# The sum behind a branch flag: a 128x1 matmul and a compare from PSUM in place of a GpSimd all-reduce over partitions

## The chip, the cores and the metric

One Trainium2 chip, all 8 NeuronCores. Each core runs the same program on its own four of the 32 batch elements; nothing is exchanged between cores. The metric is the device time of one execution in microseconds, taken at the slowest core.

## What is computed

The reference chains two graph layers on `x` (32 x 256 x 128) with an integer adjacency matrix `adj` (32 x 256 x 256). The first layer is an attention layer with a value projection for each of four edge codes; the second has two hops of graph attention. Both end in a feed-forward block with layer norms.

```
q = (src @ Wq + bq), k = (src @ Wk + bk)            # 8 heads of 16
attn = softmax(q @ k.T / sqrt(16), axis=-1)
for r in range(4):                                  # codes 0..3 of the edges
    v_r = src @ Wv[r] + bv[r]
    out = out + (attn * (adj_matrix == r)) @ v_r
x = _ln(src + out @ Wo + bo, g1, beta1)
x = _ln(x + gelu(x @ W1 + b1) @ W2 + b2, g2, beta2)
# second layer, twice:
Wh = h @ W;  e = leaky_relu(Wh @ a1 + (Wh @ a2).T, 0.2)
h = softmax(where(adj > 0, e, -9e15), axis=1) @ Wh
# then residual, layer norm, relu feed-forward, layer norm
```

The adjacency that is drawn holds only 0 and 1. The kernel must still be right for other codes, so it tests at run time whether any code outside 0 and 1 occurs, and takes one of two copies of its main program: `program(True)` does the work for the other codes too, `program(False)` leaves it out.

## The kernel before

The kernel is written per engine, with explicit semaphores. Each engine executes its list in the order written, so a wait holds everything that is written behind it on that engine. The work of a core is four batch elements b = 0..3.

**Ahead of the branch.** SyncE issues the loads. TensorE makes q and k of element 0 in plain form (`make_early`), and q and k of elements 0 to 2 in an order by feature (`make_qk`). ScalarE and GpSimd split each of those into three bf16 parts (`first_part`, `split_first`, `second_part`, `split_second`). SyncE writes the parts to a DRAM scratch (`stack_out`, L213) and reads them back as tiles `q_st`, `k_st` with up to 96 rows (`stack_in`, L225 and L227, six transfers, and for b > 0 a seventh, L233, which copies three rows of ones). `stack_in(b)` waits on SyncE for the write of `stack_out(b)`, and SyncE's list is: out 0, in 0, out 1, first half of the late weights (L238), in 1, out 2, second half (L241), in 2, out 3, in 3.

For element 0 alone the scores are also computed early in two sweeps, `scores_early(0, 0, j)` and `scores_early(0, 1, j)` for j = 0, 1 (L561), and VectorE takes their row maxima (`reduce_max`, L841), four units from the first sweep and four from the second.

**The flag.** VectorE clamps the adjacency to int8 `codes` (L1004). ScalarE squares (code - 0.5) over the 2048 codes of each partition and accumulates them into `odd_sum` (L482): 0.25 each where all codes are 0 or 1, thus exactly 512. GpSimd takes the maximum over partitions (`partition_all_reduce`, L325), VectorE compares it with 512 (L1012). Both TensorE and VectorE then load the flag into a register and branch (L814 and L1014). Ahead of its load TensorE runs 8 filler matmuls (`keep_busy`, L516). ScalarE, GpSimd and SyncE do not branch.

**Behind the branch.** GpSimd, after the all-reduce, does `split_max(0)`: five short steps that negate the row maxima of element 0 and split them in three bf16 parts (L287 to L297). TensorE turns them (`turn_max(0)`, L589, the first work of `program(False)`), ScalarE copies them out (L378), TensorE makes q and k of element 3 (L533), and goes on to `scores_t(0, u)`: transposed scores from `k_st`, `q_st` of element 0 (L611) with the maxima added by a second matmul (L615). Between them stand the value projections of elements 2 and 3 (L547). Then come `scores(1, u)` (L578), which need `q_st`, `k_st` of element 1 and feed the row maxima of element 1. From element 1 on the maxima are not added by a matmul: they are written into three rows of `q_st` by a small DMA on ScalarE's queue (L384), and `scores_t(b, 0)` waits for it. `split_second(3)`, which frees `stack_out(3)`, stands behind `split_max(1)` in GpSimd's list. The rest is an order by hand: attention, feed-forward and the two hops of the four elements interleaved.

Of the kernel before, what the change touches and what calls it, by code (L numbers as in the profile page):

```python
# [8 lines left out]
I32 = mybir.dt.int32  # L9
I8 = mybir.dt.int8  # L10
ALU = mybir.AluOpType
ACT = mybir.ActivationFunctionType
AX = mybir.AxisListType.X
RMAX = bass.bass_isa.ReduceOp.max

NCORES = 8
B_ALL, N, D = 32, 256, 128
B = B_ALL // NCORES
# [4 lines left out]
NC = N // 128  # L23
# [41 lines left out]
def build(nc, a, out):  # L65
    ctx = ExitStack()
    with ctx:
        def sb(name, shape, dt=F32):
            return ctx.enter_context(nc.sbuf_tensor(name, shape, dt))

        def sem(name):
            return ctx.enter_context(nc.semaphore(name))

        def sems(name, n):
# [9 lines left out]
        EARLY_QK, QK_BANK = (bank[4],), (bank[6], bank[3], bank[5], bank[4])  # L84
# [2 lines left out]
        S_AT = lambda b, u: EARLY_BANK[u % 4] if b < EARLY else S_BANK[u % 2]  # L87

        MAX_BANK = S_BANK[0]


        ident, identb = sb("ident", [128, 128]), sb("identb", [128, 128], BF16)
        centre, mean_w = sb("centre", [128, 128]), sb("mean_w", [128, 128])
# [19 lines left out]
        x_t = sb("x_t", [128, B, N])  # L113
        codes = sb("codes", [128, B, NC, N], I8)
        hidden_bias = sb("hidden_bias", [128, B, NC, N], BF16)
        odd_sum, odd_all, flag = sb("odd_sum", [128, 1]), sb("odd_all", [128, 1]), sb("flag", [128, 1], I32)

        whole = sb("whole", [128, 2, 2 * N])
        parts = sb("parts", [128, 2, PARTS, 2 * N], BF16)
# [39 lines left out]
        q_bias_ready, qk_mm, qk_whole, split0, split1, split2 = (sem(n) for n in (  # L159
            "q_bias_ready", "qk_mm", "qk_whole", "split0", "split1", "split2"))  # L160
        parts_ready, parts_out, stacked = sems("parts_ready", B), sems("parts_out", B), sems("stacked", B)
        mean_ready, sel_ready = sem("mean_ready"), sem("sel_ready")
# [1 line left out]
        v_mm, v_ready, vw_ready = (sem(n) for n in ("v_mm", "v_ready", "vw_ready"))  # L164
        abc_ready, prep_mm, prep_kept = (sem(n) for n in ("abc_ready", "prep_mm", "prep_kept"))
        row_means, w_centred = sem("row_means"), sems("w_centred", len(CENTRED_W))
        coded, biased, odd_counted, odd_reduced, flag_ready = (sem(n) for n in (
            "coded", "biased", "odd_counted", "odd_reduced", "flag_ready"))
        more_mm, more_ready, more_part, more_masked = (sem(n) for n in (
            "more_mm", "more_ready", "more_part", "more_masked"))  # L170
        s_mm, s_max, max_step, max_split, maxt_mm, maxt_ready = (sem(n) for n in (
# [25 lines left out]
        with nc.Block() as block:  # L197
# [53 lines left out]
            def _(pool):  # L251
# [69 lines left out]
                for b in range(2):  # L321
                    split_first(b)
                    split_second(b)
                pool.wait_ge(odd_counted, 1)
                nc.gpsimd.partition_all_reduce(odd_all[:], odd_sum[:], 128, RMAX).then_inc(odd_reduced, 1)  # L325
                pool.wait_ge(odd_reduced, 1)

                split_max(0); split_first(2); split_second(2); split_first(3); spread_a(); centre_w(0); split_max(1)
                split_second(3); split_max(2); centre_w(2); split_max(3); centre_w(3); centre_w(1)
# [2 lines left out]
            def _(act):  # L332
# [36 lines left out]
                def max_copy(b):  # L369

                    act.wait_ge(maxt_mm, b + 1)
                    if b > 0:
# [3 lines left out]
                        else:  # L376
                            act.wait_ge(max_in[b - 1], 16)
                    nc.scalar.copy(max_t[:], MAX_BANK[:, :].bitcast(BF16)[0:PARTS * H, 0:N]).then_inc(maxt_ready, 1)  # L378

# [132 lines left out]
            def _(pe):  # L512
                def keep_busy(bk, times):

                    for k in range(times):
                        nc.tensor.matmul(bk[:, 0:128], mean_w[:], mean_w[:], start=True, stop=True)  # L516

                def make_early(b):

# [17 lines left out]
                def make_values(b):  # L537

                    if b == 0:
                        pe.wait_ge(vw_ready, 1)  # L540

                    if b < 2:
                        pe.wait_ge(qk_whole, b + 1)
                    else:
                        pe.wait_ge(v_ready, b - 1)
                    for c in range(NC):
                        last = nc.tensor.matmul(V_BANK[b][:, 2 * D * c:2 * D * c + 2 * D],  # L547
                                                x_t[:, b, 128 * c:128 * c + 128],
                                                wv[:, 0:2, :].rearrange("p r d -> p (r d)"), start=True, stop=True)
                    last.then_inc(v_mm, 1)  # L550

                def scores_early(b, c, j):


                    pe.wait_ge(early_ready, b + 1)
                    if j == 0 and b + c > 0:

                        pe.wait_ge(s_max, UNITS * b + 4 * c)
                    for pair in range(4):
                        two = slice(2 * DH * pair, 2 * DH * pair + 2 * DH)  # L560
                        last = nc.tensor.matmul(EARLY_BANK[pair][:, N * j:N * j + N],  # L561
                                                early[b][two, j, 128 * c:128 * c + 128], early[b][two, 2, :],
                                                start=True, stop=True)
                        if j == 1:
                            last.then_inc(s_mm, 1)
# [240 lines left out]
                make_values(0)  # L806
                scores_early(0, 1, 0)
                make_values(1)
                scores_early(0, 1, 1)
                pe.wait_ge(qk_whole, 1)  # L810
                pe.wait_ge(mean_ready, 1)
                keep_busy(EARLY_QK[0], 8)
                pe.wait_ge(flag_ready, 1)
                odd_one = pe.value_load(flag[0:1, 0:1])  # L814
# [6 lines left out]
            def _(dve):  # L821
# [178 lines left out]
                for u in range(4):  # L1000
# [3 lines left out]
                nc.vector.tensor_scalar(codes[:].rearrange("p b c i -> p (b c) i"),  # L1004
                                        adj_in.rearrange("p b c i -> p (b c) i"), -1.0, float(R), ALU.max,
                                        ALU.min).then_inc(coded, 1)
                for u in range(4, UNITS):
                    reduce_max(0, u)
                dve.wait_ge(vw_ready, 1)
                dve.wait_ge(coded, 1)  # L1010
                dve.wait_ge(odd_reduced, 1)
                nc.vector.tensor_scalar(flag[:], odd_all[:], B * NC * N / 4.0, None, ALU.is_gt).then_inc(flag_ready, 1)  # L1012
                dve.wait_ge(flag_ready, 1)
                odd_one = dve.value_load(flag[0:1, 0:1])  # L1014
                with dve.If(odd_one > 0):
# [52 lines left out]
```

## Time and profile before

| | us |
|---|---|
| median of 3 runs, slowest core | 174.83 |
| lowest, highest of them | 174.31, 175.59 |
| span of the profiled execution, slowest core (core 6) | 172.4 |
| spans of the 8 cores in it | 167.1 to 172.4 |
| PE, PEld, DVE, ACT, POOL busy on core 6 | 135.2, 90.7, 93.3, 95.7, 31.3 |

The profile gives of the execution it shows the span, from the first to the last instruction of a core; no separate total of that execution is recorded. The span stands 2.4 us under the median of the timed runs, and that difference is taken as what lies around it. PE is TensorE's matmuls, PEld its weight loads, DVE is VectorE, ACT is ScalarE, POOL is GpSimd, SPq is SyncE issuing DMAs. The busy shares are means over a kernel with stages that differ a lot: TensorE stands nearly still for some 16 us after the first 24, and is at 9 tenths in the last 90.

### The profile page before, as it was taken

The page shows a single profiled execution, that of the slowest core. Times are in us where ns is not written, and L with a number is a line of the kernel's source. Part 1 is how long each engine was busy: PE and PEld are TensorE (multiplying, and loading weights), DVE is VectorE, ACT ScalarE, POOL GpSimd, SP SyncE. Part 2 cuts the span into 40 slices and gives each one's busy share as a digit, 9 for nine tenths or more (in the row PEclk, how much of TensorE's full clock was granted, in tenths as well). Part 3 has the DMA queues.
Part 4 walks back from the last instruction along what each step waited for, and adds up shares of the span by engine and source line. Part 5 has one row for each costly group of instructions (what it writes and reads, how often), then busy time and mean ns, then how long its engine had stood idle before and what let it go on. Part 6 is the DMA issues. An engine that isn't in the chain of part 4 may idle for free.

```text
span 172.4 us, 2313 instructions; the slowest of 8 cores (167.1 to 172.4 us)
## 1 busy us (share of the span) xinstructions
PE 135.2 (78%) x806; PEld 90.7 (53%) x806; DVE 93.3 (54%) x222; ACT 95.7 (56%) x229; POOL 31.3 (18%) x54
## 2 busy tenths in 40 slices
PE   0964940008989998359899599999999999999990
PEld 0632540004543363136456256777768879898870
DVE  0329350030276642428789918856588757784234
ACT  2460600003817112426698537899879999886762
POOL 7252020014350150001920960000000000000000
PEclk9996597555585555558999969999999999999998
DMA  5994256131643112310000000000000000000002
GB/s 83 179 242 139 72 150 172 43 101 63 183 157 88 52 43 60 87 66 34 5 0 4 0 3 6 0 0 0 2 4 0 0 0 4 0 32 0 0 0 91
DMA packets 6202, 9.33 MB, mean 54 GB/s; under 512 B 602, under 2 KB 4642, under 8 KB 6059
## 3 DMA queue, kind: packets, MB, share of 16 engines
q1 hardware_dynamic: 5962, 8.05, 17.6%
q10 hardware_dynamic: 225, 1.09, 1.6%
q8 instruction: 8, 0.13, 0.3%
q14 instruction: 7, 0.06, 0.1%
HBM read 6.97 MB, written 2.10 MB: 53 GB/s over the span
## 4 chain that ended last, share of the span: by engine, by line
PE 62%; DMA 10%; DVE 10%; issue 10%; POOL 4%; ACT 2%; SPq 1%; POOLq 0%; DVEq 0%
PE bank L629 9%; PE bank L683 8%; PE bank L697 7%; PE bank L611 5%; DMA q_st<-max_t 5%; DMA bvb<-in_bv 5%; DVE row_max L841 4%; PE bank L735 4%; PE bank L578 3%; PE bank L675 3%; PE bank L547 3%; PE bank L615 3%; PE bank L668 2%; PE bank L710 2%; PE bank L721 2%
## 5 line engine op out<-in xcount | busy, mean ns | idle before, releaser
L392 ACT ACTIVATE probs<-bank 128x512 f32<-128x512 f32 x32 | 18.6, 594 | 19.4 <-PE bank L615 11.4
L841 DVE TENSOR_REDUCE row_max<-bank 128x2 f32<-128x512 f32 x32 | 20.6, 682 | 15.7 <-PE bank L578 12.5
L854 DVE SCALAR_TENSOR_TENSOR probs_one<-codes,probs 128x1024 f32<-128x1024 int8 x16 | 19.8, 1239 | 13.6 <-ACT probs L392 13.6
L611 PE MATMUL bank<-q_st,k_st 99*128 99x256 bf16 (+1 forms) x64 | 16.2, 319 | 4.8 <-DMA q_st<-max_t 4.7
L683 PE MATMUL bank<-ff_in,w_late 128*128 128x256 f32 x64 | 16.8, 385 | 0.0
L697 PE MATMUL bank<-hid,w_late 128*128 128x256 f32 x64 | 16.4, 381 | 0.0
L589 PE MATMUL bank<-identb,max_parts 128*24 128x128 bf16 x8 | 1.4, 264 | 18.4 <-POOL max_parts L297 18.4
L378 ACT COPY max_t<-bank 24x256 bf16<-24x256 bf16 x4 | 1.4, 362 | 24.1 <-PE bank L589 24.1
L447 ACT ACTIVATE hid<-bank,cols 128x256 f32<-128x256 f32 x32 | 13.1, 475 | 2.5 <-PE bank L683 2.4
L611 PEld LDWEIGHTS bank<-q_st,k_st 99*128 99x128 bf16 (+1 forms) x64 | 6.2, 108 | 13.3 <-DMA q_st<-max_t 5.2
L697 PEld LDWEIGHTS bank<-hid,w_late 128*128 128x128 f32 x64 | 11.9, 190 | 2.1 <-issue 0.4
L683 PEld LDWEIGHTS bank<-ff_in,w_late 128*128 128x128 f32 x64 | 11.4, 190 | 2.0 <-issue 0.4
L629 PE MATMUL bank<-probs,v_base 128*32 128x256 f32 x128 | 12.3, 462 | 0.0
L578 PE MATMUL bank<-k_st,q_st 96*128 96x256 bf16 x48 | 11.1, 343 | 1.1 <-DVE row_max L841 0.6
L903 DVE TENSOR_TENSOR centred<-centred,inv_std 128x256 f32<-128x256 f32 x16 | 6.8, 424 | 9.4 <-ACT inv_std L419 8.7
L629 PE MATMUL bank<-probs_one,v_one 128*16 128x256 f32 x128 | 11.8, 443 | 0.0
L589 PEld LDWEIGHTS bank<-identb,max_parts 128*24 128x24 bf16 x8 | 0.6, 105 | 19.9 <-POOL max_parts L297 19.4
L547 PE MATMUL bank<-wv,x_t 128*128 128x256 f32 x16 | 7.6, 641 | 3.5 <-DVE bvb L998 3.5
L287 POOL TENSOR_SCALAR neg_max<-row_max 128x16 f32<-128x16 f32 x4 | 2.6, 653 | 42.7 <-DVE row_max L841 36.0
L675 PE MATMUL bank<-squares,mean_w 128*128 128x256 f32 x32 | 10.1, 396 | 0.2
L416 ACT ACTIVATE inv_std<-bank,eps 128x256 f32<-128x256 f32 x16 | 7.5, 471 | 3.1 <-PE bank L675 3.1
L735 PE MATMUL bank<-att,wh 128*128 128x256 f32 x32 | 8.6, 391 | 0.0
(119 smaller groups left out, 262.1 us busy)
## 6 DMA issues: line engine op xcount, KB each, us to landing
scr_parts<-parts SPq DMA_DIRECT2D x4, 384.0 KB, 3.3
probs_one<-in_adj_t ACTq DMA_DIRECT2D x1, 1024.0 KB, 8.7
q_st<-scr_parts SPq DMA_DIRECT2D x4, 192.0 KB
k_st<-scr_parts SPq DMA_DIRECT2D x4, 192.0 KB
w_late<-in_w_late SPq DMA_DIRECT2D x1, 768.0 KB, 5.7
w_late<-in_w_late SPq DMA_DIRECT2D x1, 640.0 KB, 10.5
q_st<-scr_parts SPq DMA_DIRECT2D x4, 128.0 KB
k_st<-scr_parts SPq DMA_DIRECT2D x4, 128.0 KB
```

Of the source, the lines that this page charges most:

```text
L392: nc.scalar.activation(probs[:, u, :], T_BANK[T_AT(b, u)][:, :], ACT.Exp).then_inc(exp_done, 1)
L447: nc.scalar.activation(hid[b][:, c, :], (X_BANK, Y_BANK)[half][b][:, at:at + N], (ACT.Gelu, ACT.Relu)[f], bias=cols[:, col:col + 1]).then_ ...
L547: last = nc.tensor.matmul(V_BANK[b][:, 2 * D * c:2 * D * c + 2 * D], x_t[:, b, 128 * c:128 * c + 128], wv[:, 0:2, :].rearrange("p r d -> p ...
L578: last = nc.tensor.matmul(S_BANK[u % 2][:, N * j:N * j + N], q_st[b][0:ROWS, h, 128 * c:128 * c + 128], k_st[b][0:ROWS, h, :], start=True, ...
L611: last = nc.tensor.matmul(here, k_st[b][0:rows, h, 128 * c:128 * c + 128], q_st[b][0:rows, h, :], start=True, stop=(b > 0))
L629: last = nc.tensor.matmul(PV_BANK[32 * g:32 * g + m, N * grp:N * grp + N], w, rhs, start=group_start, stop=True, skip_group_check=True)
L675: nc.tensor.matmul(VAR_AT[n][b][:, 0:N], mean_w[:], squares[b][:], start=True, stop=True).then_inc(var_mm[n], 1)
L683: last = nc.tensor.matmul((X_BANK, Y_BANK)[half][b][:, at:at + N], (w1, wf1)[f][:, 128 * c:128 * c + 128], ff_in[b][:], start=True, stop=True)
L697: last = nc.tensor.matmul(X_BANK[b][:, 0:N], (w2, wf2)[f][:, c, :], hid[b][:, c, :], start=False, stop=(c == FC - 1))
L735: last = nc.tensor.matmul(Y_BANK[b][:, 0:N], wh[b][:, c, :], att[b][:, c, :], start=(h == 0 and c == 0), stop=(c == NC - 1))
L841: nc.vector.tensor_reduce(row_max[:, b % 2, c, 2 * hp:2 * hp + 2], S_AT(b, u)[:, :].rearrange("p (h j) -> p h j", h=2), AX, ALU.max).then_ ...
L854: nc.vector.scalar_tensor_tensor(out=heads(probs_one[:, both, :]), in0=code, scalar=1.0, in1=src, op0=ALU.is_equal, op1=ALU.mult).then_inc ...
```

## The change

GpSimd's all-reduce and its two waits go. TensorE multiplies `odd_sum` (128 x 1) by the existing constant tile `mean_w` (128 x 128, all 1/128) into one column of bank 4, ahead of its last sweep of early scores; each output partition then holds the mean of `odd_sum` over the partitions. VectorE compares that with 512 from PSUM, ahead of its last four row maxima. The filler matmuls write the same bank, so they now stand behind the flag instead of ahead of it. The diff without the hunks that only declare names (`RMAX`, `odd_all`, `odd_reduced` go, `odd_mm` and `ODD_BANK = EARLY_QK[0]` come):

```diff
@@ -321,9 +321,6 @@
                 for b in range(2):
                     split_first(b)
                     split_second(b)
-                pool.wait_ge(odd_counted, 1)
-                nc.gpsimd.partition_all_reduce(odd_all[:], odd_sum[:], 128, RMAX).then_inc(odd_reduced, 1)
-                pool.wait_ge(odd_reduced, 1)
 
                 split_max(0); split_first(2); split_second(2); split_first(3); spread_a(); centre_w(0); split_max(1)
                 split_second(3); split_max(2); centre_w(2); split_max(3); centre_w(3); centre_w(1)
@@ -514,6 +511,12 @@
 
                     for k in range(times):
                         nc.tensor.matmul(bk[:, 0:128], mean_w[:], mean_w[:], start=True, stop=True)
+
+                def average_odd():
+
+                    pe.wait_ge(mean_ready, 1)
+                    pe.wait_ge(odd_counted, 1)
+                    nc.tensor.matmul(ODD_BANK[:, 0:1], mean_w[:], odd_sum[:], start=True, stop=True).then_inc(odd_mm, 1)
 
                 def make_early(b):
 
@@ -806,9 +809,9 @@
                 make_values(0)
                 scores_early(0, 1, 0)
                 make_values(1)
+                average_odd()
                 scores_early(0, 1, 1)
-                pe.wait_ge(qk_whole, 1)
-                pe.wait_ge(mean_ready, 1)
+                pe.wait_ge(flag_ready, 1)
                 keep_busy(EARLY_QK[0], 8)
                 pe.wait_ge(flag_ready, 1)
                 odd_one = pe.value_load(flag[0:1, 0:1])
@@ -1004,12 +1007,13 @@
                 nc.vector.tensor_scalar(codes[:].rearrange("p b c i -> p (b c) i"),
                                         adj_in.rearrange("p b c i -> p (b c) i"), -1.0, float(R), ALU.max,
                                         ALU.min).then_inc(coded, 1)
+                dve.wait_ge(odd_mm, 1)
+                nc.vector.tensor_scalar(flag[:], ODD_BANK[:, 0:1], B * NC * N / 4.0, None, ALU.is_gt).then_inc(
+                    flag_ready, 1)
                 for u in range(4, UNITS):
                     reduce_max(0, u)
                 dve.wait_ge(vw_ready, 1)
                 dve.wait_ge(coded, 1)
-                dve.wait_ge(odd_reduced, 1)
-                nc.vector.tensor_scalar(flag[:], odd_all[:], B * NC * N / 4.0, None, ALU.is_gt).then_inc(flag_ready, 1)
                 dve.wait_ge(flag_ready, 1)
                 odd_one = dve.value_load(flag[0:1, 0:1])
                 with dve.If(odd_one > 0):
```

What moves on TensorE, around the branch. Before (`hid` holds the early q and k, `bank` is PSUM):

```order
L547 MATMUL bank<-wv,x_t 128x256
L561 MATMUL bank<-hid 128x256 [waits early_ready]
L561 MATMUL bank<-hid 128x256 x3
L516 MATMUL bank<-mean_w 128x128 [waits mean_ready,qk_whole]
L516 MATMUL bank<-mean_w 128x128 x7
L814 TENSOR_LOAD flag [waits flag_ready]
L815 COMPARE_AND_BRANCH
```

and with the change:

```order
L550 MATMUL bank<-wv,x_t 128x256
L519 MATMUL bank<-odd_sum,mean_w 128x1 [waits odd_counted,mean_ready]
L564 MATMUL bank<-hid 128x256 [waits early_ready]
L564 MATMUL bank<-hid 128x256 x3
L513 MATMUL bank<-mean_w 128x128 [waits flag_ready]
L513 MATMUL bank<-mean_w 128x128 x7
L817 TENSOR_LOAD flag [waits flag_ready]
L818 COMPARE_AND_BRANCH
```

One matmul with a wait for ScalarE's count is new ahead of the last early scores, and the eight fillers wait for the flag.

What moves on GpSimd, between the splits of element 1 and those of the row maxima of element 0. Before (L325's second row is the all-reduce; the bare ISA rows are configuration instructions that the compiler puts ahead of a change of function):

```order
L278 TENSOR_TENSOR parts<-whole,parts 128x512 [waits split2]
L325 ISA
L325 ISA odd_all<-odd_sum 128x1 [waits odd_counted]
L287 ISA
L287 TENSOR_SCALAR neg_max<-row_max 128x16 [waits s_max,odd_reduced]
L290 CAST max_parts<-neg_max 128x2x8 [waits max_step]
```

and with the change:

```order
L278 TENSOR_TENSOR parts<-whole,parts 128x512 [waits split2]
L287 TENSOR_SCALAR neg_max<-row_max 128x16 [waits s_max]
L290 CAST max_parts<-neg_max 128x2x8 [waits max_step]
```

The all-reduce and both configuration instructions are gone; nothing else in GpSimd's list moves. On VectorE the compare moves from behind the last four `reduce_max` of element 0 to ahead of them. The lists of ScalarE and SyncE are the same.

## Rows read from the trace of the kernel before

**Rows 1.** The page: engines' busy time, share of span, instructions (core 6).

```profile
PE 135.2 (78%) x806; PEld 90.7 (53%) x806; DVE 93.3 (54%) x222; ACT 95.7 (56%) x229; POOL 31.3 (18%) x54
```

**Rows 2.** Spans and mean granted clock by core, three of the eight.

```profile
core 0: 172.4 us, clock 0.827
...
core 6: 172.4 us, clock 0.829
core 7: 167.1 us, clock 0.850
```

**Rows 3.** Timeline of core 6: start, us, instruction, idle before and its releaser.

```profile
31.00 0.38 POOL L325 PARTITION_ALL_REDUCE odd_all<-odd_sum  x1 [8.53 <-issue]
31.51 0.15 DVE L1012 TENSOR_SCALAR flag<-odd_all 128x1 int32<-128x1 f32 x1 [7.32 <-POOL odd_all L325]
35.36 0.42 DVE L831 TENSOR_TENSOR v_base<-bank,bvb 128x256 f32<-128x256 f32 x1 [3.70 <-issue]
38.07 0.19 POOL L287 TENSOR_SCALAR neg_max<-row_max 128x16 f32<-128x16 f32 x1 [6.69 <-issue]
39.17 0.22 POOL L297 TENSOR_TENSOR max_parts<-max_rest,max_parts 128x16 bf16<-128x16 f32 x1
39.44 0.39 PE L589 MATMUL bank<-identb,max_parts 128*24 128x128 bf16 x2 [15.78 <-POOL max_parts L297]
```

**Rows 4.** Timeline of core 6 ahead of the flag.

```profile
20.54 0.18 ACT L482 ACTIVATION_READ_ACCUMULATOR more_tmp<-codes,mhalf 128x1 f32 x1
20.78 0.89 PE L561 MATMUL bank<-hid 32*128 32x256 f32 x8
21.61 2.05 PE L516 MATMUL bank<-mean_w 128*128 128x128 f32 x16
21.70 2.48 DVE L841 TENSOR_REDUCE row_max<-bank 128x2 f32<-128x512 f32 x4 [3.11 <-PE bank L561]
```

**Rows 5.** Source line 746, nearest 128x1 fp32 matmul, core 6: ns min/median/max, starts.

```profile
L746 PE MATMUL bank<-cols,w_late x4: 212/282/352, 62.5 to 63.4; 128*128 128x1 f32 x4
```

**Rows 6.** Timeline of core 6: scores_t(0, 0), issue of stack_in(1), scores(1, 0).

```profile
31.91 0.73 SPq L225 DMA_DIRECT2D q_st<-scr_parts  x1
41.62 0.42 PE L611 MATMUL bank<-q_st,k_st 96*128 96x256 bf16 x1
49.66 0.61 PE L578 MATMUL bank<-k_st,q_st 96*128 96x256 bf16 x4
```

**Rows 7.** Timeline of core 0: issue of stack_in(1), and scores(1, 0).

```profile
32.02 0.73 SPq L225 DMA_DIRECT2D q_st<-scr_parts  x1
50.79 1.03 PE L578 MATMUL bank<-k_st,q_st 96*128 96x256 bf16 x4
```

**Rows 8.** Chain of waits of core 7 from 20 us: start, us, what.

```profile
20.54 11.32 DMA scr_parts<-parts
31.88 0.73 SPq L225
...
35.71 11.66 DMA k_st<-k_st
47.42 0.41 PE bank L578 x2
...
69.10 10.68 DMA k_st<-k_st
```

**Rows 9.** Chain of waits of core 6: the small DMA of the maxima.

```profile
66.66 8.62 DMA q_st<-max_t
```

**Rows 10.** Stretches of core 6: us, busy (count) by engine, clock, DMA share, GB/s.

```profile
24.00:28.00 4.00, 0.00 (x0) 0.00 (x0) 0.18 (x1) 0.00 (x0) 0.00 (x0) 1.00 0.73 198
39.00:48.00 9.00, 8.56 (x24) 4.56 (x25) 1.58 (x3) 5.07 (x13) 3.79 (x6) 0.50 0.44 140
48.00:52.00 4.00, 3.43 (x19) 1.75 (x18) 3.04 (x7) 0.60 (x1) 1.65 (x4) 0.93 0.33 121
```

**Rows 11.** The page: VectorE's masked products, columns as in its fifth part.

```profile
L854 DVE SCALAR_TENSOR_TENSOR probs_one<-codes,probs 128x1024 f32<-128x1024 int8 x16 | 19.8, 1239 | 13.6 <-ACT probs L392 13.6
```

More of the change, by code:

```diff
@@ L13 @@
 AX = mybir.AxisListType.X
-RMAX = bass.bass_isa.ReduceOp.max
 NCORES = 8
@@ L89, in build @@
         MAX_BANK = S_BANK[0]
+        ODD_BANK = EARLY_QK[0]
         ident, identb = sb("ident", [128, 128]), sb("identb", [128, 128], BF16)
@@ L115, in build @@
         hidden_bias = sb("hidden_bias", [128, B, NC, N], BF16)
-        odd_sum, odd_all, flag = sb("odd_sum", [128, 1]), sb("odd_all", [128, 1]), sb("flag", [128, 1], I32)
+        odd_sum, flag = sb("odd_sum", [128, 1]), sb("flag", [128, 1], I32)
         whole = sb("whole", [128, 2, 2 * N])
@@ L166, in build @@
         row_means, w_centred = sem("row_means"), sems("w_centred", len(CENTRED_W))
-        coded, biased, odd_counted, odd_reduced, flag_ready = (sem(n) for n in (
-            "coded", "biased", "odd_counted", "odd_reduced", "flag_ready"))
+        coded, biased, odd_counted, odd_mm, flag_ready = (sem(n) for n in (
+            "coded", "biased", "odd_counted", "odd_mm", "flag_ready"))
         more_mm, more_ready, more_part, more_masked = (sem(n) for n in (
```

## The prediction, made before the changed kernel was run

> **What bounds the kernel now.** I read the page first. TensorE is the busiest engine with 135.2 us, GpSimd has only 31.3 us [rows 1]: by busy time the removed instruction is worth nothing. The question is where it stands, so I read the chain of waits next, then the timeline around the flag. GpSimd's all-reduce itself takes 0.38 us, but GpSimd starts nothing for 8.53 us before it and for 6.69 us after it, and in both cases the releaser is "issue": it waited for nothing that the profile shows [rows 3]. These idle times sit exactly at the two configuration instructions of GpSimd's list. The flag is ready at 31.51 + 0.15 = 31.66. But the branch is not what TensorE waits for last: its first matmul behind the branch, turn_max(0), starts at 39.44 and was released by GpSimd's max_parts, the last step of split_max(0) [rows 3]. So the removed operation delays TensorE by both idle times, one behind the other.
>
> Then I looked at all the cores, since time is that of the slowest. The spans run from 167.1 to 172.4 [rows 2]. The chain of the fastest, core 7, has almost no GpSimd or TensorE in its first half: it goes from transfer to transfer. stack_out(1) takes 11.32 us to land, stack_in(1) is issued at 31.88, its last part lands at 47.42 and only then does scores(1, 0) start; the same happens again at stack_in(3), whose last part lands at 69.10 + 10.68 = 79.8 [rows 8]. So there is a second chain, of DMAs through the scratch, that the flag does not touch, and core 7 already runs at its pace. The gain of the change is what the other cores are behind core 7, not what the flag costs.
>
> **The change, part by part.**
>
> *The flag.* ScalarE's count is there at 20.54 + 0.18 = 20.72, and TensorE comes to its last early scores at 20.78 [rows 4], so the new wait costs TensorE about nothing on core 6. The new matmul is costed by the nearest row, a 128x1 fp32 matmul with 128x128 weights: two passes (the row counts 4 for 2 matmuls in the code) of 0.28 us [rows 5], about 0.6 us. Bounds: 0.2 us, one of its shortest passes, and 1.4 us, twice two of its longest, 0.35 us. The early scores, and VectorE's four maxima behind them, start 0.6 us later: the maxima end at 24.18 + 0.6 = 24.8. The compare costs 0.15 us [rows 3] and now stands ahead of these maxima; VectorE sat idle there for 3.11 us anyway [rows 4]. The flag is ready near 21.6 instead of 31.66.
>
> *GpSimd.* With all-reduce and configuration gone, split_max(0) starts when the maxima are there, near 24.9 + 0.2, and its five steps take 39.17 + 0.22 - 38.07 = 1.32 us [rows 3]: done at 26.4 instead of 39.39.
>
> *The branch on TensorE.* The fillers ran beside the all-reduce; now they follow the last early scores, at 22.2, and take 2.05 us [rows 4]: 24.3. What the jump then costs TensorE no row shows, since it was hidden behind GpSimd. VectorE's is visible: 3.70 us from the end of the compare to its next instruction [rows 3]. I take 3.7 us for TensorE too; bounds are 0 and 39.44 - 31.66 = 7.8 us. turn_max(0) can then start at 28.0 (24.3 to 32.1), against 39.44: **11.4 us earlier** (7.3 to 15). VectorE's own branch ends near 24.8 + 3.7 = 28.5.
>
> *What is late next.* scores_t(0, 0) needs stack_in(0). SyncE's transfers of one row of the list land in about that order, and stack_out(1), issued behind stack_in(0), has landed by 31.91 [rows 6]; so I take stack_in(0) to be there by then at the latest. scores_t(0, 0) starts between 30.5 and 31.9 instead of 41.62. From there to scores(1, 0) TensorE needed 49.66 - 41.62 = 8.0 us [rows 6]: it is ready for scores(1, 0) at 40. That needs stack_in(1). SyncE's list is unchanged, stack_out(1) depends on ScalarE and GpSimd work ahead of the all-reduce, and so stack_in(1) is still issued at 31.9. On core 7 it landed 47.42 - 31.88 = 15.5 us after its first issue [rows 8]. So scores(1, 0) starts at 31.91 + 15.5 = 47.4 on core 6: **2.2 us earlier than 49.66, and 9 of the 11.4 us are lost in a new wait of 7 us on the DMA.** On core 0 it is 32.02 + 15.5 = 47.5 against 50.79, 3.3 us earlier [rows 7]. On core 7 nothing is gained.
>
> *stack_out(2)* and the second half of the late weights can be issued some 6 us earlier, but they queue behind stack_in(1) in the same rings; this gives cover, no time. On core 7 the next fixed point is stack_in(3), there at 79.8; it is 167.1 - 79.8 = 87.3 us from the end [rows 2, 8].
>
> *The sum.* If each core keeps its rest and only shifts, core 6 ends at 172.4 - 2.2 = 170.2 and core 0 at 172.4 - 3.3 = 169.1, core 7 at 167.1. From scores(1, 0) to the end core 6 needed 122.7 us, core 0 121.6 and core 7 119.7 (span less start, [rows 2, 6, 7, 8]). Part of core 6's excess is the DMA of the maxima, which collided with stack_in(3) and took 8.62 us [rows 9]; that can fall either way on any core. The slowest of eight cores that all start at 47.5 should need 121.5 to 122: a span of 169.0, with ends of 167.1 (all like core 7) and 170.2. Against the profiled span of 172.4 that is -3.4 us. The median of the runs is 2.4 us above that span, and I keep this difference: **169.0 + 2.4 = 171.4 us, 2% less than 174.83**.
>
> The GPSIMD Engine Reference of the Trainium skill (section 4.1, Engine selection) speaks against the change: it sends a reduction along the partition dimension to GpSimd. The rows here show 0.38 us for the operation but 15.2 us of idle time around it, against some 0.6 us on TensorE. Its section 2.1 (Instruction dispatch) names about 6 us for loading code at a first call; an estimate with that page's one load alone would have turn_max(0) some 6 us earlier, at 33.4, which is still ahead of what stack_in(1) allows, and gives the same 171.4.
>
> **The rivals.**
>
> *The stack of loads sets every core's pace (same side, larger).* With TensorE early, the small DMA of the maxima goes out ahead of stack_in(3), and stack_out(3) no longer waits for a late core. Then all cores end like core 7 at 167.1, or somewhat earlier: three loads back to back at 15.5 us each would have stack_in(3) there at 47.4 + 31.0 = 78.4, 1.4 us before core 7's 79.8 [rows 8]. With the 2.4 us around the span that is 168.1 to 169.5 us. For it: core 7 does just this. Against: a maximum over eight cores rarely equals the best one. Chance 0.14.
>
> *The clock takes it back (no change).* TensorE now works from 28 to 40 and then stands still for 7 us just ahead of scores(1, 0). On core 6 it stopped at 23.66, was still granted 1.00 (2.4 GHz) in 24 to 28, and had 0.50 (1.2 GHz) in 39 to 48 when it came back; in 48 to 52, exactly where scores(1, 0) starts, it had 0.93 [rows 10]. If this good stretch is lost, its 3.43 us of matmuls take up to 3.2 us more, and the 171.4 become 174.6 at most, 173.1 to 175 with the spread over cores. For it: the new hole is certain. Against: the stretch holds waits on VectorE that absorb a part, and core 7 waited there too and still is the fastest. TensorE: Matmul & The Clock Gate in the Trainium skill (section HAM oscillation) has this as a rule: waits for a transfer between bursts of matmuls send the array back to half rate each time. By that rule the time is the one of this rival; the rows agree on the fall after a stop [rows 10]. Chance 0.16.
>
> *TensorE's jump becomes the bound (slower).* The branch now falls in 24 to 28 us, where the DMA engines are 0.73 busy with late weights [rows 10]. If fetching the far side of the branch needs them and crawls, turn_max(0) is late: it must start by 47.4 - (49.66 - 39.44) = 37.2 to cost nothing, by 39.44 to equal the kernel before, and past 41.2 the kernel is over 1% slower, some 177 us. That is a jump of 17 us in place of 3.7. VectorE's 3.70 fell in a quiet stretch, so it is no proof; but GpSimd's two configurations took 8.53 us in the loaded stretch and 6.69 in the quiet one, a factor of 1.3. Chance 0.03.
>
> *The flag comes out wrong.* If the mean rounds to anything above 512, the program for other codes runs: VectorE would have four more masked products for each of 16 blocks, 1.24 us each [rows 11], over 75 us more. All terms are 512/128 = 4, so the sum is exact. Chance 0.01.
>
> **How the numbers follow.** Forecast 171.4 with chance 0.66, its own range 169.5 to 173.0; the faster rival 0.14; the clock 0.16; slower 0.04. The range for 8 in 10 runs from 168.8 to 173.8: it leaves out the best half of the faster rival and the upper half of the clock's. Within 1% (1.75 us) is about what a measurement of this kernel can tell from no change. Faster by over 1% means under 173.1: 0.65 + 0.14 = 0.79. Within 1%: the clock's case and a rest of the forecast, 0.17. Slower 0.04.
>
> **What would show it.** No configuration and no idle time of 8 us on GpSimd; max_parts done near 26; turn_max(0) near 28, released by TensorE's own branch ("issue"), not by GpSimd; then scores(1, 0) near 47.5 on nearly all cores, released by a DMA into k_st, with an idle time of several us; spans of the cores closer together than 5 us. Wrong would be: scores(1, 0) at 40 to 45 (then the 15.5 us is not fixed and the gain is larger), turn_max(0) after 37 (then the jump is the bound), or a clock of 0.50 from 47 to 70 on every core with a span near 172.

## The result: 1.2% faster, with the new wait where it was forecast

| | before | changed |
|---|---|---|
| median of 20 runs | 174.70 us | 172.77 us |
| ratio to the kernel before | 1 | 0.988 (0.984 to 0.992) |
| the same once more, 12 runs measured later | 1 | 0.993 (0.988 to 0.998) |

The ratios here and below compare only executions in which no die of the chip was late at a lowered clock and which lie within 1.5% of the fastest of their kernel; the medians are of all runs. The forecast was 171.4 us, 0.980 of its base of 174.83; the range 168.8 to 173.8 holds the measured 172.77. The gain is 1.2%, about 2 us, where 3.4 us were forecast.

The profile taken of the changed kernel is of an execution of 174.87 us, 2.9 us over the usual 171.97. In it core 4 ended 3.3 us behind the next core, at no lower clock than the other cores of its die (0.839 against 0.821 to 0.825). Its longest span can't be set against 172.4, so the times come from the runs, and the profile is read core by core. First the flag, on its slowest core, core 4 (timeline: start, us, instruction, idle before and its releaser):

```profile
19.14 0.35 PE L519 MATMUL bank<-odd_sum,mean_w 128*128 128x1 f32 x2 [1.96 <-ACT more_tmp L479]
19.53 0.16 DVE L1011 TENSOR_SCALAR flag<-bank 128x1 int32<-128x1 f32 x1 [2.66 <-PE bank L519]
22.73 0.20 POOL L287 TENSOR_SCALAR neg_max<-row_max 128x16 f32<-128x16 f32 x1 [1.99 <-DVE row_max L844]
23.84 0.22 POOL L297 TENSOR_TENSOR max_parts<-max_rest,max_parts 128x16 bf16<-128x16 f32 x1
24.78 0.27 PE L592 MATMUL bank<-identb,max_parts 128*24 128x128 bf16 x2 [2.66 <-POOL max_parts L297]
32.04 0.39 PE L614 MATMUL bank<-q_st,k_st 96*128 96x256 bf16 x1 [5.00 <-DMA k_st<-scr_parts]
49.69 0.61 PE L581 MATMUL bank<-k_st,q_st 96*128 96x256 bf16 x2 [9.67 <-DMA k_st<-k_st]
```

Against [rows 3] the two idle stretches of GpSimd of 8.53 and 6.69 us are gone; it waits 1.99 us for the row maxima and is done with them at 24.06. The flag stands at 19.69 and turn_max(0) starts at 24.78 instead of 39.44. Then come two waits that this core did not have in the kernel before, both on DMAs: 5.00 us ahead of scores_t(0, 0), for the last part of stack_in(0), and 9.67 us ahead of scores(1, 0), for the last part of stack_in(1). Against the same core in the profile before, turn_max(0) came 13.9 us earlier (38.66 to 24.78) and nothing was left of it: scores(1, 0) is at 49.69, where it was at 49.20.

Most other cores did better. The chain of waits of core 0 (start, us, what) is now what [rows 8] showed of core 7, and that of core 1 is like it:

```profile
19.80 12.18 DMA scr_parts<-parts
32.00 0.73 SPq L225
...
35.83 10.96 DMA k_st<-k_st
46.83 0.62 PE bank L581 x2
...
68.17 10.00 DMA k_st<-k_st
78.21 0.61 PE bank L581 x2
```

From the timelines of all cores:

| core | turn_max(0) before, now | scores(1, 0) before, now | wait on the DMA ahead of it, now | span now |
|---|---|---|---|---|
| 0 | 39.80, 24.30 | 50.79, 46.83 | 7.40 | 166.6 |
| 1 | 36.64, 27.43 | 47.20, 46.27 | 7.66 | 165.8 |
| 2 | 39.04, 27.37 | 49.81, 46.85 | 7.28 | 169.8 |
| 3 | 37.68, 25.36 | 48.05, 48.03 | 7.77 | 169.5 |
| 4 | 38.66, 24.78 | 49.20, 49.69 | 9.67 | 173.1 |
| 5 | 37.28, 27.44 | 48.27, 47.52 | 7.42 | 168.8 |
| 6 | 39.44, 27.33 | 49.66, 47.98 | 7.82 | 168.6 |
| 7 | 35.86, 26.42 | 47.42, 47.79 | 9.11 | 168.5 |
| mean | 38.0, 26.3 | 48.8, 47.6 | 8.0 | |

On average turn_max(0) comes 11.7 us earlier and scores(1, 0) 1.2 us. What is missing stands in the column of waits and in the wait ahead of scores_t(0, 0), 0.8 to 5.0 us.

Further on every core meets one more wait on a DMA, one of two kinds. The chain of core 4, the slowest:

```profile
67.55 8.40 DMA q_st<-max_t
76.00 0.61 PE bank L614 x2
```

This is the small DMA of the maxima of [rows 9]. On cores 2 to 7 it is issued behind the first transfer of stack_in(3) (on core 4 at 67.55 against 66.80), and TensorE stands idle for 2.0 to 4.5 us until it lands. On cores 0 and 1 it is issued about 2 and 4 us ahead of that transfer and TensorE does not wait for it; these two cores wait for stack_in(3) instead, until 78.21 and 78.44. The kernel before shows the same two kinds: cores 0, 1, 3, 4 and 6 issued it behind stack_in(3) and waited 2.3 to 4.8 us, cores 2, 5 and 7 issued it ahead and waited at most 1.0 us. In the profiles of the kernel before and of both measurements of the changed one, a core needs 95.3 to 97.4 us from the end of the first kind of wait to its end, and 87.2 to 88.7 us from the end of the second. So the end of a core follows to within about 2 us from when this later DMA lands (70.0 to 76.2 us, or 78.2 to 81.6 us).

### The profile page after: what moved, and what is told of

Same layout as the page of the kernel before. It is cut to its first block, busy times and chain, and to the rows that moved or that the text cites. A ratio compares the mean times of both kernels' runs of the same rounds, so it can differ in the third digit from the quotient of the medians.

```text
span 173.1 us, 2311 instructions; the slowest of 8 cores (165.8 to 173.1 us)
## 1 busy us (share of the span) xinstructions
PE 135.1 (78%) x808; PEld 90.1 (52%) x808; DVE 93.2 (54%) x222; ACT 95.7 (55%) x229; POOL 30.9 (18%) x53
## 3 DMA queue, kind: packets, MB, share of 16 engines
q1 hardware_dynamic: 5962, 8.05, 16.8%
## 4 chain that ended last, share of the span: by engine, by line
PE 55%; DMA 24%; SPq 5%; DVE 5%; POOL 5%; ACT 3%; issue 2%; POOLq 0%; DVEq 0%
PE bank L632 9%; PE bank L686 8%; DMA scr_parts<-parts 8%; DMA k_st<-k_st 7%; PE bank L700 7%; DMA q_st<-max_t 5%; PE bank L614 4%; PE bank L738 4%; PE bank L581 4%; PE bank L678 3%; DMA w_qk<-in_w_qk 3%; PE bank L671 2%; SPq L225 2%; PE bank L713 2%; SPq L227 2%
## 5 line engine op out<-in xcount | busy, mean ns | idle before, releaser
L389 ACT ACTIVATE probs<-bank 128x512 f32<-128x512 f32 x32 | 18.6, 594 | 34.9 <-PE bank L618 27.1
L581 PE MATMUL bank<-k_st,q_st 96*128 96x256 bf16 x48 | 11.7, 360 | 10.5 <-DMA k_st<-k_st 9.7
L686 PE MATMUL bank<-ff_in,w_late 128*128 128x256 f32 x64 | 16.8, 385 | 0.0
L581 PEld LDWEIGHTS bank<-k_st,q_st 96*128 96x128 bf16 x48 | 4.9, 118 | 15.5 <-DMA k_st<-k_st 9.9
L686 PEld LDWEIGHTS bank<-ff_in,w_late 128*128 128x128 f32 x64 | 11.4, 190 | 2.0 <-issue 0.4
L678 PE MATMUL bank<-squares,mean_w 128*128 128x256 f32 x32 | 10.1, 396 | 0.2
L458 ACT ACTIVATE att<-hid,neg_top 128x256 f32<-128x256 f32 x16 | 8.0, 502 | 0.6 <-DVE neg_top L934 0.6
L407 ACT ACTIVATE squares<-bank,ccols 128x256 f32<-128x256 f32 x12 | 5.7, 473 | 4.6 <-PE bank L671 3.2
L536 PE MATMUL bank<-x_t,w_qk 128*128 128x256 f32 x16 | 6.8, 564 | 1.4 <-DMA w_qk<-in_w_qk 1.4
## 6 DMA issues: line engine op xcount, KB each, us to landing
w_late<-in_w_late SPq DMA_DIRECT2D x1, 768.0 KB, 14.3
```

The source lines that it names most:

```text
L389: nc.scalar.activation(probs[:, u, :], T_BANK[T_AT(b, u)][:, :], ACT.Exp).then_inc(exp_done, 1)
L458: last = nc.scalar.activation(att[b][:, c, :], edge[b][:, c, :], ACT.Exp, bias=neg_top[b][:, c:c + 1], accum_out=total[b][:, c:c + 1])
L581: last = nc.tensor.matmul(S_BANK[u % 2][:, N * j:N * j + N], q_st[b][0:ROWS, h, 128 * c:128 * c + 128], k_st[b][0:ROWS, h, :], start=True, ...
L678: nc.tensor.matmul(VAR_AT[n][b][:, 0:N], mean_w[:], squares[b][:], start=True, stop=True).then_inc(var_mm[n], 1)
L686: last = nc.tensor.matmul((X_BANK, Y_BANK)[half][b][:, at:at + N], (w1, wf1)[f][:, 128 * c:128 * c + 128], ff_in[b][:], start=True, stop=True)
```

## The experiments

In what follows a ratio is one to the kernel before, run in the same set, that is, together on one chip. Within a set the kernels can be held against each other too.

**The all-reduce put back, for nobody.** Where does its price sit: in the flag, or in GpSimd's list?

```diff
+                pool.wait_ge(odd_counted, 1)
+                nc.gpsimd.partition_all_reduce(odd_all[:], odd_sum[:], 128, RMAX).then_inc(odd_reduced, 1)
+                pool.wait_ge(odd_reduced, 1)
                 split_max(0); split_first(2); ...
```

> The changed kernel, with GpSimd's all-reduce put back ahead of split_max(0); its result is used by nothing, the flag still comes from the matmul. Theory (GpSimd's idle time around the all-reduce is the whole cost, since it holds split_max(0)): the flag is ready near 20 and both branches are taken by 26, yet turn_max(0) starts only near 36 to 39, released by GpSimd's max_parts; scores(1, 0) at 47 to 50; time as the kernel before, 174.5, ratio 0.995 to 1.005. Rival (it is the late flag and the branches behind it that cost): turn_max(0) soon after 27, time as the changed kernel, ratio 0.988.

Measured: ratio 1.012 (1.004 to 1.020), above the 0.995 to 1.005 expected. The timeline of its core 0:

```profile
20.60 3.78 PE L517 MATMUL bank<-mean_w 128*128 128x128 f32 x16
29.70 0.38 POOL L326 PARTITION_ALL_REDUCE odd_all<-odd_sum  x1 [9.16 <-issue]
37.62 0.19 POOL L288 TENSOR_SCALAR neg_max<-row_max 128x16 f32<-128x16 f32 x1 [7.54 <-issue]
38.99 0.39 PE L596 MATMUL bank<-identb,max_parts 128*24 128x128 bf16 x2 [14.60 <-POOL max_parts L298]
```

The fillers, which wait for the flag, start at 20.60: the flag is early. Yet GpSimd stands still for 9.16 us ahead of the all-reduce and 7.54 us behind it, and turn_max(0) waits for GpSimd until 38.99, on all cores 37.6 to 39.4. The whole gain is gone with the flag early, so the cost was not the flag but what stood behind the all-reduce in GpSimd's list. That this kernel is even 1.2% slower than the one before was not expected; the ratio rests on three executions of it, and the cause is open.

**The stack loads spread over more DMA engines.** If the loads take the gain, a faster load gives it back. Each load of 3, 2 or 1 parts becomes one transfer per part, 12 for 6, with the same bytes; the count of landings that TensorE waits for is raised to match (not shown).

```diff
-                        sp.dma_start(q_st[b][here]..., src[0, 0:run]).then_inc(stacked[b], 16)
-                        sp.dma_start(k_st[b][here]..., src[1, at:at + 1].broadcast_to([run, DH, H * N]))...
+                        for k in range(run):
+                            rows = slice(DH * (slot + k), DH * (slot + k + 1))
+                            sp.dma_start(q_st[b][rows]..., src[0, k]).then_inc(stacked[b], 16)
+                            sp.dma_start(k_st[b][rows]..., src[1, at]).then_inc(stacked[b], 16)
```

> The changed kernel, with each of the six stack loads of one, two or three parts written as one transfer per 16 rows (12 transfers for each batch element, the same bytes). Theory (the loads of element 1 set when scores(1, 0) starts, and they land 15.5 us after the first issue because a transfer whose outermost dimension is 3, 2 or 1 is carried by few of the 16 DMA engines): scores(1, 0) starts at 38 to 42 instead of 47.5, the 7 us of idle time ahead of it are gone, the same holds for elements 2 and 3, and the time falls by 6 to 12 us, to 161 to 167. Rival (SyncE's issuing or the DRAM scratch sets the pace): scores(1, 0) within 1.5 us of 47.5 and the time within 1% of the changed kernel, 171 to 174.

Measured: 159.17 us, ratio 0.914 (0.907 to 0.921), faster than the 161 to 167 expected; once more in another set 159.48 us, 0.911 (0.892 to 0.929). scores(1, 0) starts at 34.8 to 39.4, on average 37.4. Its row in the timeline of core 2, with no wait on a DMA (cores 1 and 6 still waited for one, 0.8 and 3.6 us):

```profile
39.37 1.03 PE L581 MATMUL bank<-k_st,q_st 96*128 96x256 bf16 x4
```

The share of the DMA engines shows why. The two stretches (us, busy and count by engine, granted clock, DMA share, GB/s) run from the first issue of stack_in(3) to its landing on core 0, with nearly no other transfer beside it, first in the changed kernel, then in this one:

```profile
64.40:78.20 13.80, 7.73 (x68) 4.12 (x66) 9.29 (x14) 9.52 (x24) 5.55 (x9) 0.92 0.18 60
```

```profile
56.60:65.00 8.40, 6.74 (x64) 3.82 (x61) 7.75 (x12) 5.68 (x14) 3.59 (x7) 1.00 0.38 95
```

The same bytes took 13.8 us at a share of 0.18, about 3 of 16 engines, and now take 8.4 us at 0.38. SyncE needs 5.9 of these 8.4 us to issue the twelve transfers one after the other (56.60 to 62.46), so a part of what is left is issuing. DMA: Bandwidth & Descriptors in the Trainium skill (Rules for kernel authors) states this: an outermost dimension of a size c under 16, such as a broadcast of c copies, keeps a transfer on at most c engines. The trace agrees, with 0.18 for transfers with an outermost 3, 2 or 1 and 0.38 for those over 16 rows.

The finer loads act in three places. stack_in(1) is issued at 26.3 us in the mean instead of 32.0; on cores 1 and 6, which waited for it, it took 10.1 and 9.8 us instead of 15.6; and the small DMA of the maxima no longer holds TensorE for more than 0.9 us on any core, where it was 2.0 to 4.5 us on six of them. The run does not separate the three. Between the two theories it decides: the loads held the gain.

**The same loads in the kernel before.** The same edit, with the flag still from the all-reduce.

> The kernel before (flag by the all-reduce), with the same finer stack loads. Theory (two chains in parallel, flag and loads, and the later one counts): the loads are early, the flag chain is as before, turn_max(0) at 36 to 40 and scores(1, 0) at 47 to 50, with no wait on a DMA; the time falls less than with the changed kernel, to 168 to 173; against the run with both edits it is 6 to 9 us slower, which is what the flag change is worth once the loads don't hide it. Rival (the flag change is worth its 2 us whatever the loads do): 2 us between the two.

Measured: 169.61 us, ratio 0.978 (0.971 to 0.984), within the 168 to 173 expected. Timeline of its core 5:

```profile
40.68 0.39 PE L589 MATMUL bank<-identb,max_parts 128*24 128x128 bf16 x2 [16.12 <-POOL max_parts L297]
50.88 0.61 PE L578 MATMUL bank<-k_st,q_st 96*128 96x256 bf16 x4
```

On the eight cores turn_max(0) is at 36.4 to 40.7 and scores(1, 0) at 47.0 to 50.9 (mean 48.5), never behind a DMA. The four kernels together:

| | stack loads as they were | finer stack loads | the loads give |
|---|---|---|---|
| flag by all-reduce | 173.5 us | 169.6 us | 3.9 us |
| flag by matmul | 171.5 to 172.3 us | 158.6 us | 12.9 to 13.7 us |
| the flag change gives | 1.2 to 2.0 us | **11.0 us** | |

The times are ratios times 173.5 us, the mean of those executions of the kernel before on which the ratios of the two runs with finer loads rest; for the changed kernel with its own loads the two ratios 0.988 and 0.993 come from other sets. The 11.0 us are more than the 6 to 9 us expected here. They are close to the 11.4 us that the forecast had at turn_max(0), and scores(1, 0) shows them too: 48.5 us in the mean with the all-reduce, 37.4 without. Two chains run side by side, and cutting one pays in full only once the other is short.

**How much cover there is.** 28 fillers instead of 8 ahead of the branch.

```diff
-                keep_busy(EARLY_QK[0], 8)
+                keep_busy(EARLY_QK[0], 28)
```

> The changed kernel with 28 instead of 8 filler matmuls ahead of the branch, which holds turn_max(0) back by 5 us (2.05 us for 8 at full clock) or up to 8 us at the half clock. Theory (turn_max(0) has 7 to 9 us of cover, first by stack_in(0), then by stack_in(1)): turn_max(0) at 29 to 36, scores(1, 0) still at 46.3 to 49.7 with 1 to 5 us of idle time left ahead of it, time within 0.5% of the changed kernel. Rival (turn_max(0) is on the path): the time rises by 4 us or more, back to the kernel before.

Measured: 172.20 us, ratio 0.990 (0.985 to 0.995), with the changed kernel at 172.45 us and 0.993 (0.988 to 0.998) in the same set. turn_max(0) starts at 31.6 to 33.5, core by core 3.9 to 8.8 us later than in the changed kernel of that set (23.5 to 27.7), and scores(1, 0) at 46.1 to 48.0, still released by the DMA on all cores, with 3.2 to 8.4 us of idle time left. No cost of the delay can be seen. (The added fillers also raised the mean clock from 0.846 to 0.863, which could hide a small one.)

> The changed kernel as it is, beside the runs of this call, so that small edits to it can be held against it. Every theory expects 0.985 to 0.992 of the kernel before, as it had.

Measured: the 172.45 us and 0.993 just given, a little above the 0.985 to 0.992 expected. Its profile is the second one of the changed kernel.

**The clock.** Fillers into the idle time ahead of scores(1, 0).

```diff
+                def fill_hole(times, more):
+                    if not more:
+                        pe.wait_ge(qk_whole, 3)
+                        keep_busy(bank[5], times)
...
-                    scores_t(0, 3); scores(1, 0); ...
+                    scores_t(0, 3); fill_hole(28, more); scores(1, 0); ...
```

> The changed kernel, with 28 filler matmuls (128x128 fp32, into a bank free at that time) on TensorE between scores_t(0, 3) and scores(1, 0), that is in the idle time ahead of scores(1, 0). They take about 7 us and are covered by the wait of 7 to 9 us. Theory (the idle time brings TensorE back at the half clock, and the half clock from 47 to 77 us that six of eight cores showed is why the gain was under the forecast): the clock is 1.00 at 47 to 52 on most cores and the time falls by 1.5 to 3 us to 170 to 171. Rival (the clock in this stretch costs nothing, since the stack loads of elements 2 and 3 set the pace anyway): time within 0.5% of the changed kernel.

> The same kernel as the one with 28 fillers in the idle time ahead of scores(1, 0), now with the changed kernel in the same call. Theory (the half clock after the idle time costs the slowest core its gain): 0.5 to 1.2% faster than the changed kernel of this call, slowest core at 167 to 168.5. Rival: within 0.4% of it.

Measured: 171.94 us, 0.986 (0.978 to 0.994), and in the second set 172.04 us, 0.990 (0.980 to 0.999), against 0.993 (0.988 to 0.998) for the changed kernel there: not to be told apart. The clock did react: its mean over the cores rose from 0.846 to 0.871. Stretches of the second set's core 2, then of core 5 of the changed kernel in the same set:

```profile
48.00:52.00 4.00, 3.43 (x29) 1.68 (x32) 3.26 (x6) 2.17 (x10) 0.00 (x0) 1.00 0.16 48
52.00:70.00 18.00, 13.68 (x109) 7.15 (x102) 11.15 (x16) 7.53 (x25) 4.00 (x6) 0.81 0.27 83
```

```profile
48.00:52.00 4.00, 4.00 (x16) 1.46 (x15) 1.84 (x4) 2.29 (x11) 0.00 (x0) 0.50 0.17 55
52.00:70.00 18.00, 15.77 (x98) 6.76 (x96) 9.57 (x13) 4.95 (x16) 3.04 (x6) 0.50 0.24 75
```

The filled core has the full clock in 48 to 52 and reaches turn_max(1) at 58.24, against 63.51. But the two spans are 166.9 and 167.0. The filled core's chain says where its lead of 5 us went:

```profile
67.52 9.99 DMA k_st<-k_st
77.56 0.61 PE bank L587 x2
```

It waits at scores(3, 0) for stack_in(3) until 77.56. The other cores agree: core 7 of the filled kernel had 1.00 and 0.81 in these two stretches and was the last of the eight to end, at 169.2, while core 3, at 0.50 in the second, ended at 167.2. So the theory that the clock took the missing gain is not borne out; the clock in this stretch is another thing that the loads hide. One thing blurs the test: on four cores the fillers outlasted the wait, and scores(1, 0) came at 48.3 in the mean instead of 47.6. TensorE: Matmul & The Clock Gate of the Trainium skill (HAM oscillation) stood beside the rival in the forecast. Its rule, half rate after waits for transfers, agrees with the changed kernel, where all eight cores had 0.50 in 48 to 52 us behind their wait; the time that it would cost is not seen.

**The late weights beside stack_in(1).** Their second half is issued 5.6 us earlier than in the kernel before (37.3 against 42.9 in the mean) and runs beside the end of stack_in(1).

```diff
                 stack_out(2)
+                sp.wait_ge(parts_out[2], 16)
                 sp.dma_start(w_late[:, W_2:W_END], ...)
```

> The changed kernel, with one wait more on SyncE: the second half of the late weights is issued only when stack_out(2) has landed, thus not beside stack_in(1). In the changed kernel it was issued at 38.1, in the kernel before at 44.3. Theory (its transfer runs beside the tail of stack_in(1) and stretches it: 14.7 to 16.8 us from first issue to scores(1, 0), worst on the core that ended last): the stretch falls to at most 15.3 on every core, and the time falls by 0.5 to 1.5 us. Rival (it has its own engines and stretches nothing): the stretch stays 14.7 to 16.8 and the time is the same, or 1 us worse since the weights of mean_rows(2) come later.

Measured: 171.19 us, 0.986 (0.977 to 0.996), against 0.993 (0.988 to 0.998) for the changed kernel in the same set; the intervals overlap, so a gain is likely and not shown. From the first issue of stack_in(1) to scores(1, 0) the eight cores took 13.7 to 15.0 us (mean 14.3), against 15.0 to 16.0 (mean 15.5) in the changed kernel of that set and 14.7 to 16.8 (mean 15.6) in the first profile. So the theory holds for the stretch: the weights beside it make it 1.2 us longer. Core 7 of the kernel before, from which the forecast took its 15.5 us, had issued them at 40.72, 6.7 us ahead of the landing, so that figure already holds a part of this.

**Two edits on top of the finer loads**, against that kernel run again in the same set.

```diff
-                keep_busy(EARLY_QK[0], 8)          # the first edit
```

```diff
+ fill_hole(8, more) ahead of scores(1, 0)           # the second
```

> The changed kernel with the finer stack loads once more, beside the two edits of it in this call. Expected as before: 0.907 to 0.921 of the kernel before, 158 to 160 us.

> The same with no filler matmuls ahead of the branch. With the finer loads nothing covers TensorE's way to turn_max(0) any more. Theory (the fillers, 2.05 us at full clock and 3.8 us at half, now lie on the path, since they follow the flag): turn_max(0) 1 to 3 us earlier on the cores where the branch released it last (near 28), there now released by GpSimd at 25 to 26, and the time falls by 0.5 to 2 us. Rival (the fillers earn their time through the clock): the clock from 24 to 40 is half on more cores and the time is the same or rises by up to 2 us.

> The same with 8 fillers more between scores_t(0, 3) and scores(1, 0), where the wait is gone now. With the finer loads TensorE's speed should set the time; the cores of the run with finer loads whose clock came to full early ended at 147.5 to 151, the others at 152 to 157. Theory (the clock now counts, and 2 us of dense matmuls there bring and keep it full): mean clocks up by 0.02 or more, slowest core under 154, time 1 to 3 us lower. Rival (fillers cost what they take): the time 1 to 2 us higher.

Measured: 159.48 us with the finer loads alone, 158.25 us, 0.907 (0.899 to 0.916), without the fillers, and 157.88 us with 8 more. The last spread over 156.08 to 161.12 us, too far for a ratio, and the two intervals overlap. Without the fillers turn_max(0) starts at 22.9 to 27.1 instead of 24.3 to 27.7: only 0.6 us earlier in the mean, not the 1 to 3 expected, and a gain in time is not shown. With 8 fillers more the mean clock over all executions rose from 0.888 to 0.907, close to the 0.02 expected, but in none of the six was the slowest core under 154 us (154.1 to 159.2). Whether they gain time is open.

The best kernel shown is the changed one with the finer stack loads: 159.2 to 159.5 us, 9% under the kernel before.

## The forecast, point by point

*What bounds the kernel: right.* Two chains, one through GpSimd's list and one of DMAs, with core 7 already at the pace of the second. The four kernels with either flag and either loads confirm both, and the all-reduce put back for nobody shows that the first runs through GpSimd's list and not through the flag.

*The flag: right, a little dear.* The matmul took 0.35 to 0.56 us in two passes, where 0.6 were taken; the compare 0.16 us, where 0.15 were. GpSimd's five steps took 1.3 us as read from [rows 3], and on core 6 they were done at 26.1, where 26.4 was forecast.

*TensorE's jump: overpriced.* I took VectorE's 3.70 us. On the seven cores where turn_max(0) was released by "issue" TensorE's idle time ahead of it was 1.33 to 2.98 us; VectorE's own was 1.35 to 2.75 us where it did not wait for values. So turn_max(0) came at 24.3 to 27.4, not at 28.0. It cost the sum nothing, being covered. The rival of a slow jump was wrong: with the DMA engines 0.41 to 0.82 busy in 24 to 28 us no jump took longer than 3 us.

*What is late next: right.* stack_in(0) was there at 30.4 to 32.0, as read from stack_out(1)'s landing in [rows 6]; TensorE was then held for 0.8 to 5.0 us. stack_in(1) came 15.6 us after its first issue in the mean, against the 15.5 read from [rows 8]. scores(1, 0) is at 47.6 in the mean, against 47.4 to 47.5, and the idle time is 8.0 us, against 7.

*The sum: its gain too large, and this is the step that failed.* It set "the slowest of eight cores that all start at 47.5 should need 121.5 to 122", hence a span of 169.0. Over the 11 executions on which the ratio rests the median was 171.97 us and lay 1.8 us above the slowest core's span, which is then 170.2. That is 1.2 us more than I set; the 2.4 us that I added for what lies around the span was 0.6 us too much and hid half of it, which is luck. Three things are seen.

First, the cores do not all start at 47.5: in the profile they are spread from 46.3 to 49.7, and in the second profile of the changed kernel the core that ended last, at 169.6, started at 49.06 and needed 120.5. The spans, forecast to lie closer together than 5 us, were 7.3 us apart in the first profile and 2.6 in the second.

Second, "each core keeps its rest and only shifts" does not hold, since the rest contains a second wait on a DMA. The forecast said of the small DMA of the maxima that it "can fall either way on any core" and gave it no term. In the changed kernel it held six of eight cores, and the slowest, core 4, until 76.00, as late as the 75.32 and 76.19 of the two slowest cores of the kernel before.

Third, the base was one execution. In 17 others of the kernel before, in the later sets, the slowest core's span was 169.8 to 173.3, 171.6 in the mean, so up to 0.8 of the 3.4 us was that core 6 and core 0 were late in the profiled one (by the ratio of the first set it is nearer 0.3).

The third is a size. How the first two share the 1.2 us is open, and that the small DMA costs time by itself is not shown: in the second profile the cores that did not wait for it waited for stack_in(3) and ended no earlier (167.4, 169.0 and 169.6, against 167.0 to 169.5). The late weights are not a fourth reason: the stretch of stack_in(1) was 15.6 us in the mean, as forecast, though the price of "cover, no time" overlooked that 1.2 us of it can be saved.

*The rivals.* The faster one, all cores at the pace of the loads, came true as a mechanism on the two cores that ended first, 0 and 1 at 166.6 and 165.8, but a maximum over eight cores did not get there: on the other six the small DMA did not go out ahead of stack_in(3), as this rival needs. The clock rival, whose 3.2 us are 3.0 by its own rows (3.43 us at 0.93 brought to 0.50), found its mechanism, 0.50 in 48 to 52 us on all cores, but not its price: filling the idle time raised the clock and no change of the time could be told. The flag came out right.

*The chances.* 0.79 stood for faster by over 1%; the measured 1.2% has an interval from 0.8 to 1.6%, and the second measurement says 0.7%. It lies at the border of "within 1%", which had 0.17. (The forecast's own chance stands once as 0.66 and once as 0.65.)

## What to carry to other kernels

An operation of 0.4 us on GpSimd that needs its own code can stop what stands behind it for 15 us; look at the idle time on both sides of it, not at its duration. Before pricing such a removal, find the next thing that its waiter needs and when that arrives on the core that is first: here 11.7 us became 1.2. Then follow each core to its next wait on a DMA as well, since a gain ahead of that wait need not arrive behind it. And look at the DMA share while a load is waited for: 0.18 of 16 engines meant that the form of the transfer, not its bytes, set the pace, and that edit was worth more than the one under study.

## What the runs showed of the hardware beyond that

The stop around GpSimd's all-reduce has two halves, 8.53 and 6.69 us in the kernel before, 9.16 and 7.54 on core 0 with the unused all-reduce, 8.68 and 7.20 on core 5 of the kernel before with finer loads. Over all cores of these three kernels the idle time ahead of it was 5.8 to 9.2 us and the one behind it 6.7 to 8.6 us. The Trainium skill's GPSIMD Engine Reference (2.1 Instruction dispatch) names some 6 us for the first call of loaded code; the shortest rows here agree with it and most are longer, and the way back to the ordinary operations costs about as much again.

A TensorE that is busy does not always have its full clock: in the second profile of the changed kernel core 5 was granted 0.50, the 1.2 GHz level, from 48 to 70 us with 19.77 of 22 us busy, while core 2 of the filled kernel, which had run the fillers ahead of scores(1, 0), was granted 1.00 and then 0.81 in the mean, with 17.11 us busy. Fillers did not always keep it: cores 1 and 3 of that kernel had 1.00 in 43 to 48 us and 0.50 from 52 to 70 us.
